# Two 16-head attentions: transposes two steps behind the scores, a step's four masks ahead of its maxima, turned heads copied ahead of the exponentials

## What was changed

LA goes from 1 to 2, with 12 instead of 8 buffers of exponentials, 8 instead of 4 of turned heads, and 8 instead of 6 of masked scores. VectorE copies its turned head first in a step, then makes the step's four masks, then its four maxima. ScalarE copies a turned head before the exponentials of the item at the same place. The output of a row moves with LA. The `twins == 1` stage keeps its order.

```diff
--- before.py
+++ after.py
@@ -757,7 +757,7 @@
     n, S = len(items), len(items[0][1])
     W = sum(nk for _, _, nk in items[0][1])
     PER_ROW = n // G
-    LA, NP, NPT, NSB, RLAG = (1, 8, 8, 6, 4) if twins == 2 else (2, 6, 4, 4, 3)
+    LA, NP, NPT, NSB, RLAG = (2, 12, 8, 8, 4) if twins == 2 else (2, 6, 4, 4, 3)
     total, steps = ROWS * n, ROWS * n // G
     if MQ == 2:
         UNITS = [[("k", 0)], [("q", 0)], [("v", 0)], [("v", 1)]]
@@ -1104,10 +1104,12 @@
                         if step == LA + 2 and 0 < r < ROWS:
                             root(r - 1)
                         for d in range(G):
-                            if u < steps:
+                            if twins == 1 and u < steps:
                                 exponent(u * G + d)
                             if u >= LA and not by_dve(("p", (u - LA) * G + d)):
                                 take_turned((u - LA) * G + d)
+                            if twins == 2 and u < steps:
+                                exponent(u * G + d)
                             if d == G // 2 - 1 and u < steps:
                                 for r_, what, i in units_at(u):
                                     if what != "k":
@@ -1250,21 +1252,28 @@
                     for what, i in in_order:
                         if what == "k":
                             project(0, i)
-                    scale_mask(0)
-                    for g in range(total + 2 * G):
+                    if twins == 1:
+                        scale_mask(0)
+                    for g in range(total + (LA + 1) * G):
                         r, i = divmod(g, n)
                         u, d = divmod(g, G)
+                        if twins == 2 and d == 0:
+                            if u > LA:
+                                take_turned((u - LA) * G - 1)
+                            for ahead in range(G if g < total else 0):
+                                scale_mask(g + ahead)
                         if i == 2 and r + 2 < ROWS:
                             slice_c(r + 2)
                         if i == 3 and r + 1 < ROWS:
                             hide(r + 1)
                         if i == (LA + 2) * G and 0 < r < ROWS and kind == "latent":
                             spread(r - 1)
-                        if i == (LA + 2 + (kind == "latent")) * G and 0 < r < ROWS:
-                            output(r - 1)
+                        done = g // n - 1 if twins == 1 else (g - (LA + 2) * G) // n - 1
+                        if (g - (LA + 2 + (kind == "latent")) * G) % n == 0 and 0 <= done < ROWS - 1:
+                            output(done)
                         if RLAG <= g < total + RLAG:
                             reciprocal(g - RLAG)
-                        if g + 1 < total and d < G - 1:
+                        if twins == 1 and g + 1 < total and d < G - 1:
                             scale_mask(g + 1)
                         if g < total:
                             maximum(g)
@@ -1272,9 +1281,8 @@
                             for r_, what, i_ in units_at(u):
                                 if what == "k":
                                     project(r_, i_)
-                            scale_mask(g + 1)
-                        if twins == 2 and d == 1 and g > G + 2:
-                            take_turned(g - G - 2)
+                            if twins == 1:
+                                scale_mask(g + 1)
                     if kind == "latent":
                         spread(ROWS - 1)
                     output(ROWS - 1)
```

## What the kernel has to compute

```python
def _L1_attn_ref(x, Wq, Wk, Wv, Wo, bo, w, v):
...
    def proj(W):
        return (x @ W).reshape(b, n, h, hd).transpose(0, 2, 1, 3)
    q, k, val = (proj(Wq), proj(Wk), proj(Wv))
    pos = jnp.arange(n)
    R = jnp.abs(pos[:, None] - pos[None, :]).astype(x.dtype)
    wv = w[:, None, None]
    vv = v[:, None, None]
    R_hat = (1.0 + jnp.exp(vv)) / (1.0 + jnp.exp(vv - wv * R))
    scores = jax.nn.relu(jnp.einsum('bhqd,bhkd->bhqk', q, k)) * R_hat[None]
    causal = jnp.triu(jnp.ones((n, n), dtype=bool), k=1)
    scores = jnp.where(causal[None, None], -jnp.inf, scores)
    attn = jax.nn.softmax(scores / np.sqrt(hd).astype(x.dtype), axis=-1)
    ctx = jnp.einsum('bhqk,bhkd->bhqd', attn, val)
    ctx = ctx.transpose(0, 2, 1, 3).reshape(b, n, h * hd)
    return ctx @ Wo + bo

def _L1_xattn_ref(values, keys, query, mask, Wv, Wk, Wq, Wo, bo):
...
    D = E // H
    n, lq, e = query.shape
    v = (values @ Wv.T).reshape(n, -1, H, D)
    k = (keys @ Wk.T).reshape(n, -1, H, D)
    q = (query @ Wq.T).reshape(n, lq, H, D)
    score = jnp.einsum('nqhd,nkhd->nhqk', q, k)
    score = jnp.where(mask == 0, jnp.float32(-1e+20), score)
    attn = jax.nn.softmax(score / jnp.sqrt(jnp.float32(D)), axis=-1)
    out = jnp.einsum('nhqk,nkhd->nqhd', attn, v).reshape(n, lq, H * D)
    return out @ Wo.T + bo
...
x = x + _L1_attn_ref(_layernorm(x, axis=-1), ...)
x = x + _L1_xattn_ref(ctx_1024, ctx_1024, _layernorm(x, axis=-1), mask_Bx1xSxS2_ik0, ...)
```

## The kernel as it stood

| | |
|---|---|
| time, median of 3 | 4050.57 us (4039.32 to 4052.47) |
| the profiled execution's own time | 4057.19 us |
| its span | 4055.4 us |
| PE busy | 3038.9 us (75%) |
| DVE busy | 2394.7 us (59%) |
| ACT busy | 1787.1 us (44%) |
| POOL busy | 706.4 us (17%) |
| granted TensorE clock, mean | 0.876 of full speed |

### Its profile

One profiled execution on the slowest core, in us unless ns is written; L12 is line 12 of the kernel. 1 busy time (PEld: TensorE's weight loads), 2 busy tenths in 40 slices (PEclk: granted clock), 3 DMA queues, 4 the chain that ended last, 5 costly groups with the idle time before them and its releaser, 6 DMA issues. The chain is left out here.

```text
span 4055.4 us, 55228 instructions
## 1 busy us (share of the span) xinstructions
PE 3038.9 (75%) x18517; PEld 2176.5 (54%) x18517; DVE 2394.7 (59%) x5328; ACT 1787.1 (44%) x4230; POOL 706.4 (17%) x821
## 2 busy tenths in 40 slices
PE   4889998899777884776777554685694549898687
PEld 3666766666665572444444323345693335555375
DVE  5777677766565226665666676996015665555323
ACT  4666666666322223664666262403231125555211
POOL 0000000001111320443434000000210003323412
PEclk7999999999888997888888777897797679999799
DMA  3110111111001591000000000001781000000466
GB/s 102 38 37 30 45 42 35 35 32 48 17 1 70 179 315 60 1 1 20 9 6 1 24 0 3 1 0 43 289 297 44 0 25 2 1 1 1 151 212 215
DMA packets 96626, 246.88 MB, mean 61 GB/s; under 512 B 15936, under 2 KB 62272, under 8 KB 91360
## 3 DMA queue, kind: packets, MB, share of 16 engines
q1 hardware_dynamic: 87520, 219.56, 16.1%
q0 software_dynamic: 8688, 23.78, 1.5%
q10 hardware_dynamic: 144, 0.07, 0.0%
HBM read 204.21 MB, written 39.15 MB: 60 GB/s over the span
## 5 line engine op out<-in xcount | busy, mean ns | idle before, releaser
L2772 POOL TENSOR_TENSOR L0a_sum_sq<-L0a_sum_sq,L0a_sq 128x512 f32<-128x512 f32 x56 | 76.9, 1373 | 969.9 <-ACT L0a_sq L2714 969.9
L1128 POOL TENSOR_TENSOR L3x_p<-L3x_p,L3x_rsum 128x512 f32<-128x512 f32 x128 | 133.2, 1042 | 560.9 <-DVE L3x_rsum L1209 560.9
L2818 DVE SCALAR_TENSOR_TENSOR L0a_xf<-L0a_xc,L0a_conv,L0a_xf 128x256 f32<-128x256 f32 x432 | 191.4, 512 | 30.2 <-ACT L0a_xf L2679 28.9
L2630 ACT ACTIVATE L0a_ex<-bank,L0a_nb 128x128 f32<-128x128 f32 x512 | 145.1, 369 | 98.5 <-PE bank L2561 97.9
L1190 DVE SCALAR_TENSOR_TENSOR L3x_s<-bank,L3x_bias 128x512 f32<-128x512 f32 x128 | 86.6, 682 | 156.5 <-PE bank L974 156.5
L2827 DVE TENSOR_TENSOR L0a_ru<-bank,L0a_um 128x512 f32<-128x512 f32 x128 | 88.1, 689 | 153.3 <-PE bank L2553 148.3
L2481 PE MATMUL bank<-x_feat,L0a_wx 128*128 128x256 f32 x576 | 153.1, 416 | 18.8 <-DMA L0a_wx<-in_L0a_wx 13.1
L1128 POOL TENSOR_TENSOR L1x_p<-L1x_p,L1x_rsum 128x512 f32<-128x512 f32 x128 | 133.1, 1041 | 193.9 <-DVE L1x_rsum L1209 193.9
L1816 PE MATMUL bank<-L2a_half,L2a_diag 128*128 128x512 f32 x328 | 144.1, 600 | 28.4 <-ACT L2a_diag L1799 28.4
L1132 POOL TENSOR_TENSOR L1a_p<-L1a_p,L1a_rsum 128x128 f32<-128x128 f32 (+1 forms) x256 | 124.3, 507 | 180.1 <-DVE L1a_rsum L1209 175.5
L985 PE MATMUL bank<-ident,L1x_p 128*128 128x128 f32 x512 | 88.1, 312 | 79.3 <-POOL L1x_p L1128 45.9
(11 more groups left out here) (728 smaller groups left out, 8317.9 us busy)
## 6 DMA issues: line engine op xcount, KB each, us to landing
L2f_wt<-in_L2f_w SPq DMA_DIRECT2D x23, 2180.0 KB
L0f_wt<-in_L0f_w SPq DMA_DIRECT2D x39, 898.0 KB
L3f_wt<-in_L3f_w SPq DMA_DIRECT2D x39, 768.0 KB
L0a_wx<-in_L0a_wx SPq DMA_DIRECT2D x72, 256.0 KB, 3.1
L0a_wz<-in_L0a_wz SPq DMA_DIRECT2D x32, 512.0 KB, 4.4
L0f_xs<-rows_by_expert SPq DMA_DIRECT2D x39, 128.5 KB, 4.1
L3f_xs<-rows_by_expert SPq DMA_DIRECT2D x39, 128.5 KB
rows_by_expert<-L0f_zeros SPq DMA_DIRECT2D x4, 1028.0 KB, 11.6
```

Of the source, the lines that this page charges most:

```text
L1128: last = nc.gpsimd.tensor_tensor(both, both, rsum[r % 2][:, i, :].unsqueeze(2).to_broadcast([P, S, NK]), ALU.mult)
L2630: last = a(ex[g % 3][:, j, b * P:(b + 1) * P], bank[:, at:at + P], ACT.Exp, bias=nb[r % 2][:, b, h:h + 1])
L2818: vec.scalar_tensor_tensor(out=xf[q % 4][:, j, :], in0=xc[q % 3][:, j, i:i + T], scalar=conv[:, 2 * p + j, i:i + 1], in1=xf[q % 4][:, j, : ...
```

## Measured

Run time went down by 1.8%.

The changed kernel takes 3976.18 us (median of 4, 3966.87 to 3986.51), the kernel before 4051.52 us beside it: a ratio of 0.9823, 95% interval 0.9801 to 0.9845, or 75 us less. Its profiled execution has a span of 3976.8 us.

The account below looks back on a forecast made before the run. A chain of handshakes, no engine's work, was taken to bound both 16-head loops. 93 + 20 - 12 - 8 = 93 us off 4050.6 gave 3958 us, range 3915 to 4008.

Parts of the forecast that it names:

- The waits for the division go: 93 us off: TensorE's transposes in both 16-head loops: a whole step more, 8 to 10 us, removes all waits for GpSimd's division, 93 us.
- The strongest case that it put against itself: Division waits turn into waits for two transposition banks behind ScalarE's exponentials: about 4063 us; slower by over 0.3% given 0.03.
- Part of the copy waits goes too, 20 us: Both loops: VectorE copies its turned head before the four masks, removing 20 of 58 us of copy waits.
- ScalarE's order becomes the next limit, 12 us back: TensorE's next projection waits for a bank while ScalarE does two heads of exponentials: 12 us charged over 64 steps.
- Filling and draining cost 8 us: Both loops: the extra step of filling and draining costs 8 us.

## Afterwards

### Why the prediction was right in direction and range, and where its sum was wrong

The forecast was 3958 us, between 3915 and 4008; the kernel took 3976.18 us.

**The main cause.** The kernel gained 1.8% (4051.52 to 3976.18 us) because three things were done at once: transposes two steps behind the scores instead of one (the lag), VectorE's copy of its turned head first in a step, and ScalarE's copies ahead of its exponentials. The lag alone and each pair of the three were tried, and none gives it. TensorE passed three gates in each step of both attention loops: GpSimd's division of the exponentials, VectorE's copy of its turned head out of a bank, and ScalarE's copies of the other three. They stand in parallel, so the latest one is the wait. With the lag alone the kernel took 4037.51 us (ratio 0.9966): waits for the division went from 92.6 us to nothing, waits for VectorE's copy from 60.0 to 119.9 us. With the lag and ScalarE's new order, 4038.72 us and 119.3 us. With the lag and VectorE's new order, 4044.68 us: 8.5 us for VectorE's copy, but 117.5 us for ScalarE's, which stood behind exponentials. With both new orders and no lag it was 5.0% slower than before, 4257.93 us, with 291.7 us for the division. With all three, 62.9 us of such waits are left in all (7.9, 27.7 and 27.3 us).

**"The waits for the division go: 93 us off."** The waits went (7.9 us left), the 93 us did not follow. This is the step that failed: a wait row was taken as the price of its cause. The lag alone was worth 14 us by the ratio 0.9966; the rest of the gain, some 60 us, came only with the orders, for which the prediction counted 20 us off and 12 us back. The strongest case that it put against itself, that these waits merely turn into waits for the two banks behind ScalarE's exponentials, is what happened with the lag and VectorE's order; with the lag alone they turned into waits behind VectorE's copy. It did not happen with the whole change, and neither of the two runs reached the 4063 us that it named.

**"Part of the copy waits goes too, 20 us."** They fell by 32.3 us (60.0 to 27.7). But VectorE's order saves more than that, as the lag alone had made 119.9 us of them.

**"ScalarE's order becomes the next limit, 12 us back."** The engine was right, the size was not: 61.9 us of waits for ScalarE. TensorE now waits 27.3 us for ScalarE's turned heads, 8.8 and 5.9 us for its copies of values and queries, and 19.9 us for its copy of a row's result ahead of the output projection. VectorE's read of the output bank, which the prediction didn't name, adds 13.1 us ahead of the keys. That is 75 us, of which the kernel before had 1.6; ahead of the scores it waits 2.3 us more than before. So 117 us of waits were taken off (84.7 and 32.3) and some 76 us given back, which is the 41 us by which TensorE's idle time fell.

**"Filling and draining cost 8 us."** From the last scores to the end the loops take 22.2 and 26.0 us, before 18.5 and 21.2 us: 8.5 us more for draining alone, which is the size charged. What filling costs was not separated; the first transposes start 1.4 and 2.2 us later behind the first scores than before.

**What the sum left out: the clock.** Of the 72.2 us that the two loops lost, 31.1 us are TensorE's busy time with the same matmuls, at a granted clock of 0.94 and 0.92 instead of 0.88 and 0.84. So the idle time fell by only 41 us, not by the 93 us of the sum, and the busy time made up for part of the miss; the total of 75 us lies near the forecast 93 us for a reason that was not forecast. With the idle time alone the kernel would have taken some 4010 us (an estimate, 4051.5 less 41), at the edge of the forecast range; that the time fell well inside it is in part luck. The clock can account for the fall of the busy time: an estimate from the rows, with busy time taken to go inversely with the granted clock, 200.13 x 0.88 / 0.94 + 239.91 x 0.84 / 0.92, gives 406 us, and 409 were measured. Busy time does not go by the clock alone, though: with all of the change but the four masks first it is 416.8 us at 0.95 and 0.94, and the 512 score matmuls of L1x cover 57.9 us instead of 41.8 with nearly the same mean (426 and 413 ns).

Two stretches of the kernel before, 4.1 and 5.2 us in L1a, show what TensorE did before the clock fell:

```profile
1776.00:1780.10 4.10, 1.78 (x23) 1.17 (x22) 3.07 (x9) 3.27 (x13) 1.00 (x3) 1.00 0.00 2
1780.10:1785.30 5.20, 4.33 (x26) 2.45 (x26) 2.96 (x11) 2.65 (x10) 2.89 (x6) 0.67 0.00 0
```

```profile
1780.15 0.52 PE L985 MATMUL bank<-ident,L1a_p 128*128 128x128 f32 x3 [2.36 <-POOL L1a_p L1132]
```

In the first it works 1.78 us of 4.10; the row of its next transposes shows 2.36 us of waiting for a division in one piece. The clock granted in it is 1.00 (2.4 GHz). In the second, right after, the mean is 0.67, a mix with the 1.2 GHz level. The changed kernel shows the same order of things in an L1x step where VectorE is late; four stretches in order:

```profile
1994.00:1996.00 2.00, 2.00 (x25) 1.56 (x24) 2.00 (x5) 2.00 (x10) 1.56 (x2) 1.00 0.00 0
1996.60:1999.90 3.30, 0.66 (x4) 0.42 (x4) 3.23 (x8) 2.52 (x9) 1.04 (x1) 1.00 0.29 84
1999.90:2002.40 2.50, 2.46 (x21) 1.06 (x21) 2.50 (x6) 0.00 (x0) 0.00 (x0) 0.64 0.00 0
2002.40:2005.10 2.70, 2.70 (x15) 2.02 (x11) 2.49 (x7) 2.08 (x8) 2.68 (x3) 0.71 0.00 0
```

It works 2.00 of 2.00 us at 1.00, then 0.66 of 3.30 us, and then gets 0.64 and 0.71 for the next 5.2 us of work. The Trainium skill, "TensorE: Matmul & The Clock Gate", section "What's actually happening", says that a gate between the clock and the array lets pulses through by how busy TensorE has been recently. The trace agrees with it here: in both places the low level follows the idle stretch. Over the eight kernels a longer L1x loop never has the higher clock. It has 0.94 at 270.8 and 272.9 us, 0.92 at 289.8, 0.87 at 315.9 and 316.2, 0.84 at 323.2 and 329.2, 0.76 at 427.6 us. A faster clock shortens a loop as well, and no run separated the two directions; that shorter waits raised the clock is therefore likely, but not shown.

**A part of the change costs time.** With all of it but the four masks first, the kernel took 3958.46 us (ratio 0.9774, 0.9752 to 0.9797), below the change (0.9801 to 0.9845). The four masks delay the maxima (ScalarE waits 57.9 us for them in L1x, 21.0 us without), and by the program's order the reciprocals and divisions behind them. Without them first TensorE's waits for VectorE's copies are 9.3 us instead of 27.7, and of the waits given back 13.1 us (VectorE's read of the output bank) and 14.7 us (ScalarE's copies of values and queries) are gone, against 13.1 us more ahead of the scores. The row work adds to the cost: VectorE does a row's output, slice, bias and keys in one step, and TensorE waits up to 2.7 us for its next copy of a turned head. With slice and bias a step later the L1x loop was 272.9 us, not 289.8, though the whole kernel (3972.69 us) can't be told from the change.

### What to carry to other kernels

A total of waits behind one engine is no price for removing it: list every gate that the waiting engine has in that step and ask when the second latest opens, since here removing 93 us of division waits gave 14 us, and the copies had to come forward on both engines to give 75. When a pipeline is deepened, put what frees a shared bank first in each engine's order, on all engines that free it (without the deeper lag the same orders cost 5.0% here), and try each reordering by itself, as the four masks first cost some 18 us here (3976.18 against 3958.46 us without them). Look also at where deepening moves the once-per-row work, as it may land on a step that is full.

### What the runs showed of the hardware

A plain float32 copy on VectorE, 128x512 from SBUF to SBUF, takes 0.42 us in the L1x stage of the kernel before, and 1.24 us in five of its eight instances in the changed one. The copy's line in each, before and then after (min/median/max ns):

```profile
L1142 DVE COPY L1x_cb<-ctx_feat x8: 417/420/428, 1914.2 to 2127.7; 128x512 f32<-128x512 f32 x8
```

```profile
L1144 DVE COPY L1x_cb<-ctx_feat x8: 418/1242/1246, 1875.9 to 2068.4; 128x512 f32<-128x512 f32 x8
```

One such copy starts at 1994.00 us in the changed kernel and ends at 1995.25. GpSimd's divisions around it (start us, duration, instruction):

```profile
1992.92 2.04 POOL L1130 TENSOR_TENSOR L1x_p<-L1x_p,L1x_rsum 128x512 f32<-128x512 f32 x2 [6.30 <-DVE L1x_rsum L1211]
1995.40 1.04 POOL L1130 TENSOR_TENSOR L1x_p<-L1x_p,L1x_rsum 128x512 f32<-128x512 f32 x1 [0.44 <-DVE L1x_rsum L1211]
```

The second of the first two divisions starts at 1993.92 us, just ahead of the copy, and ends at 1994.96 us; the copy ends 0.29 us behind it. The bias that VectorE makes from 1995.82 us on takes 0.90 us, beside a division that ends at 1996.44; in the kernel before it takes 0.42 us. With all of the change but the four masks first, where a division ends within 0.03 us of the copy's start, the same copy took 0.418 us again.

The other side of it stands in the L1a stage of the changed kernel, where the same copy is never slow:

```profile
L1144 DVE COPY L1a_cb<-ctx_feat x8: 412/416/426, 1608.8 to 1766.1; 128x512 f32<-128x512 f32 x8
```

Five of these eight start within 0.01 us of a 128x128 division, the first at 1645.85 us. There it is the division that is long, 0.67 us against a mean of 0.41 us of its form, and it ends 0.26 us behind the copy. The Trainium skill, "SBUF — State Buffer", section "SBUF: two separate sides", says that VectorE in some modes and GpSimd take turns at a shared pair of ports, each for a whole instruction. The trace agrees: in L1x the copy and the bias end only after the division that started ahead of them, and in L1a the division ends only after the copy. No run took the divisions off GpSimd. What it costs VectorE is small, an estimate of 5 x 0.82 = 4.1 us for the copies, but it falls into the step that is already full.
